# Zeroing on ScalarE, an image's stack in four DMAs, own banks for first keys and values, and a new order

### Which lines change?

- **Zeroing.** The two memsets of `stack` leave POOL. ACT writes the same zeros with six activations (four of 64 partitions and two of 32, each 2048 columns), ahead of its copy of the folded weights. Image 0's stack waits for six signals.
- **Stack.** The four parts in `split` now stand in the order QLO, KHI, QHI, KLO within each image's own place, so that the pairs (QLO, KHI) and (QHI, KLO) are each 2 KB in one piece. The pair (QHI, KHI) goes in two DMAs of 128 KB. The first, QHI, waits for QHI alone; (QLO, KHI) and then KHI go when QLO and KHI are there; (QHI, KLO) goes last, when KLO is there. The wait for the place in `stack` comes first.
- **Banks.** K of batches 0 and 1 goes to the batch's early bank (bL, bE[0]), V of both to bT. K there no longer waits for QLO, V no longer for KLO; s1 of batch 2 waits for KLO of batch 0, and E0 of image 0 for KLO of batch 1.
- **Order.** New numbers in the tables. Sorted out, the steps that change place are these. SP: st of image 6 goes ahead of block 1's loads, st of image 7 ahead of block 4's. PE: S0 of images 1 to 7 goes behind an E of the image before it (E2), for image 4 also behind s1 of batch 4, for images 1, 3 and 5 also behind y or w of a batch, for images 2, 6 and 7 behind E2 alone; E4, E5 and V0 go ahead of the last S; the values of a batch go behind the first steps after ot; for many images S2 is swapped with nt. DVE: x1 goes ahead of S2 or S4, xl or ln ahead of S5. ACT: E5 and oc go ahead of mt, q or k. POOL: cum of images 5, 6 and 7 goes one block's Y earlier, wo of several images one place earlier. In the last table, Y of blocks 17, 19, 20 and 30 goes ahead of one X (or H) on PE, and likewise on DVE.

```diff
--- before.py
+++ after.py
@@ -29,7 +29,7 @@
 WARM_AT = 6
-QHI, QLO, KHI, KLO = range(4)
+QLO, KHI, QHI, KLO = range(4)
...
@@ -41,6 +41,7 @@
 STACKED = 3
+STACK_DMAS = 4
...
@@ -138,28 +139,30 @@
     "xg": 0, "s1": 1, "p1": 3, "pt": 4, "z": 6, "zs": 7, "o": 9, "s2": 10, "v": 10, "p2": 12, "qt": 14,
-    "f": 15, "y": 17, "ys": 18, "w": 19, "x1": 21, "ln": 23, "xl": 24, "lt": 25, "q": 26, "k": 28, "va": 30}
+    "f": 15, "y": 17, "ys": 18, "w": 19, "x1": 21, "ln": 23, "xl": 24, "lt": 25, "q": 26, "k": 28, "va": 32}
 AT_STAGES = {
-    "st": -16, "S0": -13, "S1": -12, "S2": -11, "S3": -10, "S4": -9, "S5": -8, "mt": -6, "mr": -5, "E0": 0,
-    "E1": 1, "E2": 3, "E3": 4, "E4": 7, "E5": 10, "V0": 6, "V1": 12, "oc": 13, "oT": 14, "on": 15, "ot": 15,
+    "st": -18, "S0": -12, "S1": -12, "S2": -10, "S3": -10, "S4": -8, "S5": -7, "mt": -6, "mr": -4, "E0": 0,
+    "E1": 1, "E2": 3, "E3": 4, "E4": 7, "E5": 8, "V0": 8, "V1": 12, "oc": 12, "oT": 14, "on": 15, "ot": 15,
...
 MO_BEGIN = (
-    127, 133, 137, 142, 145, 149, 152, 157, 161, 167, 171, 173, 176, 181, 182, 185, 188, 194, 195, 198, 199,
-    203, 205, 206, 208, 210, 213, 215, 217, 219, 221, 223, 225, 227, 230, 232, 235, 237, 239)
+    127, 133, 137, 142, 145, 150, 152, 158, 161, 167, 171, 174, 176, 181, 182, 185, 188, 193, 196, 198, 201,
+    207, 210, 211, 213, 216, 219, 221, 223, 225, 227, 229, 231, 234, 236, 239, 242, 244, 247)
 MO_STAGES = {
-    "load": -6, "X": 0, "H": 3, "Y": 6}
+    "load": 3, "X": 0, "H": 3, "Y": 6}
...
 LATER = {
-    "sp": {"nt": -2, "X": 4, "tab": -1, "mt": -3, "V0": 2, "on": -2, "V1": 2, "E4": -1, "load": -2},
-    "pool": {"pt": -1, "Y": 1, "H": -2, "v": -1, "k": -2, "wo": -1, "V1": -3, "o": 1, "S5": -3, "n2": -2,
-        "f": 1, "ln": 1, "x1": 1, "S4": -3, "load": 2, "z": 1, "xg": 1, "ot": 1, "xl": 2, "w": -3, "X": -1,
-        "q": 1},
-    "act": {"H": 1, "va": 4, "Y": -2, "qt": 1, "X": 1, "S3": -2, "load": -2, "ys": 3, "p2": -2, "S0": 1,
-        "V0": -1, "S5": 1, "tab": -2},
-    "pe": {"st": -2, "p1": 3, "load": 2},
-    "dve": {"load": 4, "pt": 1, "mr": 2, "on": -1, "V1": 5, "qt": 3, "H": 4, "ln": -1, "E2": -1}}
+    "sp": {"nt": -2, "X": 2, "tab": -1, "mt": -2, "V0": 3, "on": -3, "V1": 5, "E4": -1, "load": -6, "H": -2,
+        "Y": -4, "E0": -4, "E2": 2, "n2": 4, "S3": 2, "cum": 2, "oc": 2, "lg": 1, "S0": -3},
+    "pool": {"pt": -1, "Y": 3, "H": 6, "v": -2, "k": -1, "wo": -4, "V1": -3, "o": 1, "S5": -3, "n2": -1,
+        "f": -2, "ln": 1, "x1": 1, "S4": -4, "load": 2, "xg": 1, "ot": 1, "xl": 2, "w": -3, "X": -4, "q": 2,
+        "ys": 1, "E5": -1, "oc": 2, "E1": 1, "lg": 1, "s2": 1, "va": -2, "mt": -3, "nt": -2},
+    "act": {"H": 1, "va": 4, "Y": -9, "X": 4, "S3": -1, "load": 2, "S0": -2, "V0": -2, "S5": 2, "tab": -2,
+        "E1": 1, "S2": 2, "f": -2, "v": 1, "on": -2, "x1": 3, "V1": -1, "S1": -1},
+    "pe": {"st": -2, "p1": 3, "load": 8, "n2": -1, "ln": 3, "p2": -2},
+    "dve": {"load": 6, "pt": 3, "mr": -1, "on": -1, "V1": 4, "qt": 1, "H": 8, "ln": -1, "E2": -2, "E4": -1,
+        "st": 2, "lt": 1}}
...
@@ -290,7 +293,7 @@
-        split = sb("split", [P, 4, WTOK], F32R)
+        split = sb("split", [P, WIDE, 4, TOK], F32R)
...
@@ -357,6 +360,9 @@
+        def images(ap):
+            return ap.rearrange("p (i n) -> p i n", n=TOK)
+
...
@@ -386,7 +392,7 @@
-        at_stack = [sig(f"at_stack{two}", 16 * STACKED) for two in range(2)]
+        at_stack = [sig(f"at_stack{two}", 16 * STACK_DMAS) for two in range(2)]
...
@@ -426,9 +432,11 @@
-        def tokens_of(i):
-
-            return slice(place_of(i) * TOK, (place_of(i) + 1) * TOK)
+        def k_bank(g):
+            return banks_of(g)[0] if g < 2 else bM
+
+        def v_bank(g):
+            return bT if g < 2 else bM
...
@@ -469,21 +477,28 @@
                 if what == "st":
-                    g = BATCH_OF[i]
-                    own = tokens_of(i)
+                    g, two, at = BATCH_OF[i], i % 2, place_of(i)
+
+                    def rows_of(n):
+                        return slice(K_FIRST + n * DK, K_FIRST + (n + 1) * DK)
+
+                    if i == 0:
+                        sp.wait_ge(su_stack, 1)
+                        sp.wait_ge(su_clear, 6)
+                    if i >= 2:
+                        sp.wait_ge(at_c.sem, at_c.nth(i - 2, UNITS))
                     sp.wait_ge(qk_qhi.sem, qk_qhi.nth(g))
+                    sp.dma_start(stack[rows_of(0), two, :, 0, :].bitcast(F32), split[:, at, QHI, :].bitcast(F32))\
+                      .then_inc(at_stack[two].sem, 16)
...
                     sp.wait_ge(qk_khi.sem, qk_khi.nth(g))
+                    sp.dma_start(stack[rows_of(1), two, :, :, :].bitcast(F32), split[:, at, QLO:KHI + 1, :].bitcast(F32))\
+                      .then_inc(at_stack[two].sem, 16)
+                    sp.dma_start(stack[rows_of(0), two, :, 1, :].bitcast(F32), split[:, at, KHI, :].bitcast(F32))\
+                      .then_inc(at_stack[two].sem, 16)
                     sp.wait_ge(qk_klo.sem, qk_klo.nth(g))
-                    if i == 0:
-                        sp.wait_ge(su_stack, 1)
-                        sp.wait_ge(su_clear, 2)
-                    if i >= 2:
-                        sp.wait_ge(at_c.sem, at_c.nth(i - 2, UNITS))
-                    for n, (q, k) in enumerate(((QHI, KHI), (QLO, KHI), (QHI, KLO))):
-                        sp.dma_start(stack[K_FIRST + n * DK:K_FIRST + (n + 1) * DK, i % 2, :, :, :].bitcast(F32),
-                                     split[:, q:k + 1:k - q, own].bitcast(F32))\
-                          .then_inc(at_stack[i % 2].sem, 16)
+                    sp.dma_start(stack[rows_of(2), two, :, :, :].bitcast(F32), split[:, at, QHI:KLO + 1, :].bitcast(F32))\
+                      .then_inc(at_stack[two].sem, 16)
...
@@ -538,10 +553,6 @@
                 .then_inc(su_pow, 1)
-            pool.wait_ge(su_pow, 1)
-            pool.memset(stack[0:K_FIRST, :, :, :, :].bitcast(F32).rearrange("p a h q n -> p (a h q n)"), 0.0).then_inc(su_clear, 1)
-            pool.memset(stack[96:P, :, :, 0, :].bitcast(F32), 0.0).then_inc(su_clear, 1)
-            pool.wait_ge(su_clear, 2)
...
@@ -608,6 +619,13 @@
+            act.wait_ge(su_zero, 1)
+            for two in range(2):
+                for q in range(2):
+                    act.activation(stack[0:K_FIRST, two, :, q, :], zero[0:K_FIRST, 0:TOK].unsqueeze(1)
+                                   .broadcast_to([K_FIRST, HEADS, TOK]), ACT.Copy).then_inc(su_clear, 1)
+                act.activation(stack[96:P, two, :, 0, :], zero[96:P, 0:TOK].unsqueeze(1)
+                               .broadcast_to([P - 96, HEADS, TOK]), ACT.Copy).then_inc(su_clear, 1)
...
@@ -676,10 +694,10 @@
                     act.wait_ge(qk_q.sem, qk_q.nth(g))
-                    act.activation(split[:, QHI, tk], late[:, tk], ACT.Identity, bias=bq_s[:, 0:1]).then_inc(qk_qhi.sem, 1)
+                    act.activation(split[:, im, QHI, :], images(late[:, tk]), ACT.Identity, bias=bq_s[:, 0:1]).then_inc(qk_qhi.sem, 1)
...
                     act.wait_ge(qk_k.sem, qk_k.nth(g))
-                    act.activation(split[:, KHI, tk], late[:, tk], ACT.Identity, bias=col[:, B_AK:B_AK + 1])\
+                    act.activation(split[:, im, KHI, :], images(k_bank(g)[:, tk]), ACT.Identity, bias=col[:, B_AK:B_AK + 1])\
...
@@ -771,6 +789,8 @@
                         pe.wait_ge(l0_fe.sem, l0_fe.before(g))
+                    if g == 2:
+                        pe.wait_ge(qk_klo.sem, qk_klo.nth(0))
...
@@ -828,12 +848,20 @@
                 if what == "k":
-                    pe.wait_ge(qk_qlo.sem, qk_qlo.nth(g))
-                    pe.matmul(late[:, tk], W[:, W_AK, :], ln1T[:, tk], start=True, stop=True).then_inc(qk_k.sem, 1)
+                    if g < 2:
+                        pe.wait_ge(l0_fe.sem, l0_fe.nth(g))
+                    else:
+                        pe.wait_ge(qk_qlo.sem, qk_qlo.nth(g))
+                    pe.matmul(k_bank(g)[:, tk], W[:, W_AK, :], ln1T[:, tk], start=True, stop=True).then_inc(qk_k.sem, 1)
                 if what == "va":
-                    pe.wait_ge(qk_klo.sem, qk_klo.nth(g))
+                    if g == 0:
+                        pe.wait_ge(su_dve, 14)
+                    if g == 1:
+                        pe.wait_ge(qk_vb.sem, qk_vb.nth(0))
+                    if g > 1:
+                        pe.wait_ge(qk_klo.sem, qk_klo.nth(g))
                     for t in range(tl.start, tl.stop):
-                        mm = pe.matmul(late[:, t * P:(t + 1) * P], ln1T[:, t * P:(t + 1) * P], W[:, W_AV, :],
+                        mm = pe.matmul(v_bank(g)[:, t * P:(t + 1) * P], ln1T[:, t * P:(t + 1) * P], W[:, W_AV, :],
...
@@ -851,7 +879,7 @@
                     if kind == "row0":
-                        pe.wait_ge(at_stack[two].sem, at_stack[two].nth(i // 2, 16 * STACKED))
+                        pe.wait_ge(at_stack[two].sem, at_stack[two].nth(i // 2, 16 * STACK_DMAS))
...
@@ -877,6 +905,7 @@
                     if i == 0 and u == 0:
```

(11 more changed lines are left out.)

### Where does the old version spend its time?

The page is one execution under the profiler, slowest core; times in us unless marked ns, Lnnn a source line. Parts: engine busy times, 40 slices in busy tenths (PEclk is TensorE's granted clock), DMA queues, the critical chain, the costliest instruction groups (busy, mean ns, idle before and its releaser), DMA issues. The chain is left out here.

```text
span 388.3 us, 7037 instructions
## 1 busy us (share of the span) xinstructions
PE 271.6 (70%) x2209; PEld 226.5 (58%) x2209; DVE 196.8 (51%) x682; ACT 122.9 (32%) x331; POOL 113.9 (29%) x110
## 2 busy tenths in 40 slices
PE   0538987799768776757684748895898487889800
PEld 0437886678356465344472546784777487889800
DVE  3765554356355857429477626276335712132226
ACT  1102223023432433414232313253354323445500
POOL 5670122010220321420405101425236433344410
PEclk9999999699886998969996779899699969999965
DMA  8999106700060430330700490911443156666346
GB/s 246 323 398 394 51 2 82 81 3 2 3 81 1 58 54 0 75 36 6 108 0 24 107 171 23 187 49 36 122 121 101 43 132 168 172 154 170 93 120 205
DMA packets 35412, 40.78 MB, mean 105 GB/s; under 512 B 3873, under 2 KB 25510, under 8 KB 35376
## 3 DMA queue, kind: packets, MB, share of 16 engines
q1 hardware_dynamic: 32128, 35.24, 37.3%
q0 software_dynamic: 2272, 4.22, 4.1%
q10 hardware_dynamic: 976, 0.88, 1.0%
HBM read 20.18 MB, written 14.17 MB: 88 GB/s over the span
## 5 line engine op out<-in xcount | busy, mean ns | idle before, releaser
L729 ACT ACTIVATE hT<-bS,w1b 128x128 f32<-128x128 f32 x124 | 35.2, 369 | 39.7 <-PE bS L983 38.2
L586 POOL DMA_INDIRECT rows_in<-lnx,slot x32 | 31.9, 998 | 51.6 <-DVE slot L1293 43.7
L999 PE MATMUL bM<-w2s,hT 128*128 x248 | 35.9, 290 | 9.7 <-DVE y L1374 6.9
L707 ACT ACTIVATE ec<-bE 128x512 f32<-128x512 f32 x48 | 28.4, 594 | 44.6 <-PE bE L896 28.3
L1008 PE MATMUL bA<-causalb,identb 128*128 128x128 bf16 x480 | 35.7, 231 | 8.2 <-DVE bq_s L1067 8.2
L1008 PEld LDWEIGHTS bA<-causalb,identb 128*128 128x128 bf16 x480 | 32.6, 105 | 10.9 <-DVE bq_s L1067 8.3
L999 PEld LDWEIGHTS bM<-w2s,hT 128*128 128x128 f32 x248 | 31.7, 200 | 12.1 <-issue 12.0
L983 PE MATMUL bS<-xbT,w1b 128*128 128x128 f32 x248 | 33.6, 281 | 0.0
L983 PEld LDWEIGHTS bS<-xbT,w1b 128*128 128x128 f32 x248 | 31.1, 197 | 0.2
L595 POOL DMA_INDIRECT rows_out<-y,goes x22 | 21.3, 970 | 30.5 <-DVE y L1374 30.5
L1374 DVE TENSOR_TENSOR y<-bM,b2r 128x128 f32<-128x128 f32 x31 | 9.0, 291 | 40.4 <-PE bM L999 38.6
(11 more groups left out here) (279 smaller groups left out, 601.3 us busy)
## 6 DMA issues: line engine op xcount, KB each, us to landing
w1b<-w SPq DMA_DIRECT2D x39, 258.0 KB, 2.8
rows_in<-hT SPq DMA_DIRECT2D x1, 8256.0 KB, 26.8
stack<-split SPq DMA_DIRECT2D x24, 256.0 KB, 6.0
xb<-rows_in SPq DMA_DIRECT2D x39, 64.5 KB, 2.3
w2s<-w SPq DMA_DIRECT2D x8, 256.0 KB, 7.9
stack<-rows_out SPq DMA_DIRECT2D x8, 256.0 KB, 4.7
x_all<-xT SPq DMA_DIRECT2D x2, 512.0 KB, 5.6
out<-t SPq DMA_DIRECT2D x4, 256.0 KB, 2.5
```

What stands on the lines that cost most here:

```text
L586: pool.indirect_dma_start(out=rows_in, out_offset=bass.IndirectOffsetOnAxis(ap=slot[:, i, k, t:t + 1], axis=0), in_=lnx[:, i * TILES + t, ...
L707: act.activation(to, bE[u % 2][:, :], ACT.Exp).then_inc(at_e.sem, 1)
L729: last = act.activation(hT[:, b % 2, k, :], mo_banks(b)[1][:, k * P:(k + 1) * P], ACT.Relu, bias=w1b[:, b % W_RING, HID + k:HID + k + 1])
L999: mm = pe.matmul(y_bank, hT[:, two, k, :], w2s[:, bass.ds(e, 1), k, :].rearrange("p a c -> p (a c)"), start=(k == 0), stop=(k == HB - 1))
```

### How long did it take before?

| what | value |
|---|---|
| median of 3 runs (lowest, highest) | 395.2 us (389.41, 395.47) |
| the profiled execution | 390.16 us |
| its span, first to last instruction | 388.3 us |
| PE busy, share of the span | 271.6 us, 70% |
| DVE, ACT, POOL busy | 196.8, 122.9, 113.9 us |
| mean granted clock of PE | 0.894 of full |
| `stack<-split`, 24 DMAs of 256.0 KB | median 6.0 us to landing |
| a block's weights, 39 DMAs of 258.0 KB | median 2.8 us to landing |
| a block's rows, 39 DMAs of 64.5 KB | median 2.3 us to landing |

### What was predicted before the run?

SP's expert loads bound the stretch after image 7 lands; the start and attention images set that landing. Terms 8.2 + 11.3 + 3.9 + 1.25 = 24.7 us off 390.2 give 365.5; forecast 367 us, range 354 to 380.

### Faster or slower?

The kernel now needs 7.6% less time.

| kernel | median us | lowest, highest | runs | profiled execution, its span |
|---|---|---|---|---|
| before | 395.34 | 389.41, 395.49 | 4 | 390.2, 388.3 |
| changed | 362.69 | 359.55, 364.62 | 4 | 363.3, 361.4 |

The ratio is 0.9237, 95% interval 0.9074 to 0.94. Forecast were 367 us and a range of 354 to 380.

The account below looks back on a forecast made before the run.

Parts of the forecast that it names:

- Start: Kernel start: without POOL's memsets DVE's copies shorten and PE starts at 17.76 instead of 25.93, 8.2 us.
- Stack's transport: Stack DMAs before S0: early sending, with the first 256 KB at the fast rate, brings S0 2.0 us earlier.
- The rival with slow transport throughout: Stack DMAs: all that follows K goes at 110 GB/s, giving 371 us; chance 0.2.
- Stack's waits: S0's waits for the stack: image 0 2.0, image 2 2.2, image 4 3.6, image 6 3.5, sum 11.3 us.
- the fillers: PE work moved ahead of S0 fills what is left of its wait: 1.6 us image 4, 0.5 images 2 and 6.
- three gains on top of each other: S0 of image 6: 2.0 from the DMAs, 0.5 from E2, 1.0 from SP sending the stack before block 1's loads.
- the rival "order is neutral": Fixed engine orders: waits closed in one place open in the next, 17.5 us left, 374 us; chance 0.13.
- the scatter's 1.25: POOL: the scatter of image 7 goes ahead of block 12's, 304.49 becomes 303.22, 1.25 us.
- DVE's layer norm ahead of the maxima: Transpose after the layer norm: its three waits, 7.4 us, shrink by 1.3 each, 3.9 us.
- The unpriced clock: PE's granted clock, 0.88 from 92 to 311 us: with fewer waits up to 6 us more may come.
- The opposite rival: PE between 92 and 311 us: mean clock 0.70 rather than 0.88 adds 41 us, giving 408; chance 0.03.
- The tail: Last table: Y of blocks 17, 19, 20 and 30 one step earlier, under SP's pace: 0, between -1.5 and +2.

Follow-up runs that it names:

- E0: Not a run: a PE step of an attention image; E0 of image 7 is one of the events at which spans are cut.
- E2: Not a run: a PE step of an attention image, two heads, 0.5 us of PE; S0 of the next image now stands behind it.
- E5: Not a run: a step of an attention image; the new order puts it ahead of the last S on PE and ahead of mt, q or k on ACT.
- six: The changed kernel with each image's stack sent in six DMAs of 128 KB instead of four, each part sent once written: 361.12 us, ratio 0.9243.
- sent late: The changed kernel with all four stack DMAs issued only when K's low part is there: 366.79 us, ratio 0.9391.

### Why was the prediction right, point by point?

The time was right (367 forecast, 362.7 measured), and the mechanism of the first three parts; of the fourth, the order, the size and half of the cause were off. The sum of terms was 24.7 us against 26.9 in the pair of profiled executions.

- **Start: 8.2 forecast; PE starts 8.4 us earlier.** ACT's price of 1.89 us for 2048 columns, worked out from two exponentials, was 1.86 to 1.91. Cover of 0.4 us was 0.3. Undoing it costs 7.5 (medians) to 9.5 us (ratios), and alone it gave 7.8 between the fastest executions, 5.3 between the medians and 9.4 in PE's idle time.
- **Stack's transport: right.** The burst at the fast rate came back (214 GB/s for 1.25 us, then 97, where the earlier trace rows had 213 and 110), and 7.7 us from K high to S0 stand against the 7.5 that my 160.3 to 167.8 makes. The rival with slow transport throughout would have had 8.7. Over the four images the transport's part is 7.5 us, where I had 4 x 2.0. In the kernel before, image 0 shows that the fast start goes with the pause: 211 GB/s from 62.2 to 63.4, then 108 to 134 in every microsecond to 74, though the first DMA of image 1 starts in there without a pause. The Trainium skill, "SBUF — State Buffer", section "Door 1: The DMA port swizzle", has about 109 GB/s for 16 partitions, as the limit that their ports set for large transfers; it says nothing of packets, which my sentence gave to it. The long part of the transport agrees with it, the first 256 KB again don't.
- **Stack's waits: the mechanism right, the fillers too large.** Forecast were 2.2 us from image 2 (all its wait), 3.6 from image 4, 3.5 from image 6. The waits fell by 0.2 (2.2 to 2.0), 5.0 (5.5 to 0.5) and 1.7 (5.0 to 3.3): 6.9 instead of 9.3. I had written that after image 0 less than 2 us would be left; it is 5.8. At images 2 and 6 only E2 is new in the gap, half a us. For image 2 I had counted the whole wait away, and for image 6 three gains on top of each other, while block 0's loads still stood ahead of the stack on SP. The step that fails here is to take every us off the landing, and every us of filler, from the wait: other waits moved into the gap (3.1 us at image 4), and at image 2 PE's work in the gap took 6.0 us at 0.82 before and 4.2 at full clock now, so that S0 came 1.9 us sooner and its wait fell by 0.2.
- **Banks: 0, measured 0** (0.9975, an interval that holds 1, PE's idle time the same 116.7).
- **Order: the step that was mis-sized.** Counted with its fillers it was worth 8.4 us in the prediction (the 7.2 that the rival "order is neutral" takes away, and the scatter's 1.25). Alone it brought 14.7 by the ratio (11.0 to 18.4 by the interval) and 12.4 by the two spans. By stretches: 0.4 up to S0 of image 0, then 7.2 to E0 of image 7, the same figure as mine but of other terms (xl 2.9 where I had 3.9, oc and ao 1.7 where I had none), then 2.8 instead of 1.25 and 2.0 in the tail instead of 0. Of the 2.8, 1.5 us are PE's busy time (27.80 to 26.32) at a clock of 0.96 instead of 0.93. Of the tail I can't say whether it is the order's. From the last scatter to the end the kernels with the old order had 80.0 (before), 79.6 (banks), 79.4 (changed, old order), 78.8 (stack) and 78.7 us (zeroing), those with the new order 78.7 (changed, and with zeroing on POOL), 78.0 (order alone), 77.9 (six) and 77.5 (sent late).
- **The cause of the order's gain was half wrong too.** I put 3.9 of it to DVE's layer norm ahead of the maxima. In the full order the waits for xl fell by 2.9; but DVE's new order alone loses 2.2%. It pays together with PE's new order (0.9742), and more with ACT's, which writes E5 and oc early (0.9598).
- **The unpriced clock.** I had said that up to 6 us more could come. In the long stretch PE's busy time fell by 2.2 us for the same work, in the whole span by 2.7 (271.6 to 268.9). The opposite rival, a clock low enough to make it slower, has nothing for it: 0.88 against 0.87.
- **The tail: 0 forecast, 1.4 measured**, within the spread named above; SP's pace behind the landing as the bound fits the run that takes three loads out of it (1.1 to 2.6 us).

So the total was met partly by luck, because errors cancelled: the stack's waits behind image 0 gave 2.4 us less than I counted and xl 1.2 less (7.4 to 4.7), the clock, the landing and the tail 4.4 more, and oc and ao 1.7 that I had not counted.
